# Second stage of an attention and feed-forward kernel: the first tile's transposing DMAs are issued after four of twelve weight loads

### What does this kernel compute?

```python
def reference(x, ctx_4096, L0_ffn_route_w, L0_ffn_A, L0_ffn_Bw,
              L1_ffn_W, L1_ffn_b, L1_ffn_A, L1_ffn_B, L1_ffn_gate_w, L1_ffn_gate_b):
    # x, ctx_4096: (8, 512, 2048) f32, so 4096 rows of 2048
    x = x + _L0_xattn_ref(_layernorm(x, axis=-1), ctx_4096, ctx_4096)
    x = x + _L0_ffn_ref(_layernorm(x, axis=-1), L0_ffn_route_w, L0_ffn_A, L0_ffn_Bw)
    x = x + _L1_xattn_ref(_layernorm(x, axis=-1), ctx_4096)
    # the last stage, the one that the change touches:
    x = x + _L1_ffn_ref(_layernorm(x, axis=-1), L1_ffn_W, L1_ffn_b, L1_ffn_A, L1_ffn_B,
                        L1_ffn_gate_w, L1_ffn_gate_b)
    return x

def _L1_ffn_ref(hidden_states, W, b, A, B, gate_w, gate_b):   # W: (2048, 2048), A: (64, 2048)
    out = jnp.einsum('bsd,od->bso', hidden_states, W) + b
    x = hidden_states.reshape(-1, d_in)
    probs = softmax(x @ gate_w.T + gate_b)                     # 4 ranks: 8, 16, 32, 64
    routing_weights, selected = jax.lax.top_k(probs, 1)
    routing_weights = routing_weights / jnp.sum(routing_weights, axis=-1, keepdims=True)
    ...                     # of the four LoRA products x A[:r]^T B[:, :r]^T the selected one
    return out + final.reshape(bsz, seq, -1)
```

### What was edited?

SP's program in pass B is put in another order: loads 0 to 3 (the second quarter of the weight), the gate bias, then tile 0's two transposing DMAs (the only DMAs in the stage of slot -1; slot -2 has none), then the constants `b_up` and `bias`, then loads 4 to 11, and then the stages from slot 0 on. No DMA is added or taken away, and the other engines' programs are the same.

```diff
         def _(sp):
-            for g in range((NQ - 1) * DC // 4):
+            def load_w(g):
 
                 q, c = divmod(4 * g + DC, DC)
                 if g >= 4:
...
                 sp.dma_start(wt.raw(4 * g, 4),
                              w[c * P:(c + 4) * P, q * Q:(q + 1) * Q].rearrange("(a p) n -> p a n", p=P)
                              ).then_inc(w_loaded[g % 4], 16)
-                if g == 1:
-                    sp.dma_start(gb_sb[:], gate_b).then_inc(gb_loaded, 16)
-                if g == 3:
-                    for row in (0, MAXR):
-                        sp.dma_start(stage_up[row:row + MAXR, :], b_up).then_inc(const_loaded, 16)
-                    for row in (BIAS_HIGH, BIAS_LOW):
-                        sp.dma_start(stage_bias[row:row + 1, :], bias).then_inc(const_loaded, 16)
...
-            schedule(sp, stages)
+            for g in range(4):
+                load_w(g)
+            sp.dma_start(gb_sb[:], gate_b).then_inc(gb_loaded, 16)
+            stages(Slot(-1))
+            for row in (0, MAXR):
+                sp.dma_start(stage_up[row:row + MAXR, :], b_up).then_inc(const_loaded, 16)
+            for row in (BIAS_HIGH, BIAS_LOW):
+                sp.dma_start(stage_bias[row:row + 1, :], bias).then_inc(const_loaded, 16)
+            for g in range(4, (NQ - 1) * DC // 4):
+                load_w(g)
+            for s in range(0, tiles):
+                stages(Slot(s))
```

### What does the profiler show before the change?

How to read it: one execution, slowest core, us unless ns; L and a number is a source line. 1 busy time by engine, 2 the same in 40 slices (tenths; PEclk the granted TensorE clock), 3 DMA queues, 4 the chain that set the end, 5 groups by cost and what they waited for, 6 DMA issues and landing times. The chain is left out here.

```text
span 3029.9 us, 40923 instructions
## 1 busy us (share of the span) xinstructions
PE 2815.4 (93%) x17088; PEld 1615.5 (53%) x17088; DVE 1584.6 (52%) x3380; ACT 985.1 (33%) x1509; POOL 158.2 (5%) x619
## 2 busy tenths in 40 slices
PE   3889899998989999899838999999999999999999
PEld 2666566666666566566413444444444444444444
DVE  5887878888787878878536222222222222222221
ACT  4555536465464545534315101101101111110110
POOL 0000000000000000000000000000000000000000
PEclk7999999999999999999969999999999999999999
DMA  7224224152432425124172223222322322322321
GB/s 280 76 98 174 84 100 186 70 209 76 156 123 96 167 93 209 50 98 167 56 229 56 70 61 79 76 68 66 84 70 56 84 70 56 84 70 58 82 61 37
DMA packets 191870, 309.51 MB, mean 102 GB/s; under 512 B 137731, under 2 KB 137731, under 8 KB 166659
## 3 DMA queue, kind: packets, MB, share of 16 engines
q1 hardware_dynamic: 191686, 306.89, 30.7%
HBM read 206.20 MB, written 67.11 MB: 90 GB/s over the span
## 5 line engine op out<-in xcount | busy, mean ns | idle before, releaser
L185 PE MATMUL bw_bank<-wt,lnT 128*128 128x512 f16 x4608 | 1012.9, 380 | 3.0 <-DVE wt L172 3.0
L185 PEld LDWEIGHTS bw_bank<-wt,lnT 128*128 128x128 f16 x4608 | 450.9, 98 | 545.3 <-DVE wt L172 5.0
L1231 DVE SCALAR_TENSOR_TENSOR xt<-bw_bank,unscale,xt 128x512 f32<-128x512 f32 x128 | 93.2, 749 | 791.2 <-PE bw_bank L1343 791.2
L185 PE MATMUL w_bank<-ctxN,probT 128*128 128x512 f16 x1536 | 338.7, 380 | 2.7 <-DVE probT L627 1.4
L185 PE MATMUL bw_bank<-w,lnT 128*128 128x512 f16 x1536 | 337.4, 380 | 0.0
L1185 ACT ACTIVATE gate<-gate,small 128x4 f32<-128x4 f32 x32 | 9.5, 297 | 965.8 <-DVE small L1256 965.8
L185 PEld LDWEIGHTS w_bank<-ctxN,probT 128*128 128x128 f16 x1536 | 149.6, 98 | 199.0 <-DVE probT L627 14.6
L185 PEld LDWEIGHTS bw_bank<-w,lnT 128*128 128x128 f16 x1536 | 148.3, 98 | 174.2 <-issue 1.0
L1309 DVE TENSOR_TENSOR ln_half<-ln,ln_half 128x1024 f16<-128x1024 f32 x64 | 78.4, 1225 | 211.9 <-ACT ln_half L1207 211.7
L185 PE MATMUL t_bank<-ctxT,ln3T 128*128 128x512 f16 x768 | 170.7, 379 | 5.1 <-DVE expT L627 3.2
L185 PE MATMUL t_bank<-w,ln3T 128*128 128x512 f16 x768 | 171.0, 379 | 3.8 <-DVE expT L627 3.8
(11 more groups left out here) (158 smaller groups left out, 3246.0 us busy)
## 6 DMA issues: line engine op xcount, KB each, us to landing
xt<-x SPq DMA_DIRECT2D x64, 1024.0 KB, 6.9
crow<-c_rows SPq DMA_DIRECT2D x32, 1024.0 KB, 4.9
ctxN<-c_rows SPq DMA_DIRECT2D x32, 1024.0 KB, 5.4
x<-xt SPq DMA_DIRECT2D x32, 1024.0 KB, 3.9
out<-xt SPq DMA_DIRECT2D x32, 1024.0 KB, 4.8
w<-c_cols SPq DMA_DIRECT2D x16, 1024.0 KB, 9.2
ctxT<-c_cols SPq DMA_DIRECT2D x16, 1024.0 KB, 9.0
ln2T<-w SPq DMA_DIRECT2D x32, 512.0 KB, 6.0
```

The costliest lines, as they stand in the source:

```text
L185: last = nc.tensor.matmul(dst, left(hl, c), right(hr, c), start=(c == 0 and n == 0), stop=(stop and c == blocks - 1 and n == 2))
L1231: nc.vector.scalar_tensor_tensor(part, wbank.bank("main", slot, k)[:], unscale[:, 0:1], part, ALU.mult, ALU.add).then_inc(wbank.sem("main" ...
```

### How fast was the old version?

| what | value |
|---|---|
| median of 3 runs | 3032.45 us (3031.37 to 3034.21) |
| the profiled execution, its own time | 3031.66 us |
| span of the profile | 3029.9 us, 40923 instructions |
| PE (TensorE matmul) busy | 2815.4 us, 93% of the span |
| DVE / ACT / POOL busy | 1584.6 / 985.1 / 158.2 us |
| chain that ended last, by engine | PE 46%, DMA 1%, DVE 1%, ACT 1% |
| weight loads `wt<-w` in pass B | 12 of 1024.0 KB, issued from 1526.4 to 1557.4 us |

### What did the forecast say?

The prediction took the chain from the first tile's transposes through the gate, weight splits and TensorE to bound the kernel: 3032.45 - 19.7 = 3012.8 us, predicted as 3013 us, between 3006 and 3021.

### What happened to the run time?

The kernel now needs 0.72% less time.

The changed kernel takes 3011.2 us (median of 4 runs, 3009.77 to 3012.21) against 3032.91 us for the kernel before beside it; the ratio is 0.9928, with a 95% interval of 0.9911 to 0.9945. That is 21.7 us less. The profiled executions differ by 20.5 us in span (3029.9 and 3009.4 us).

What follows compares the result with a forecast made beforehand.

Steps and rivals of the forecast that it cites:

- The place: At the seam of the passes TensorE waits for the first tile's transposes until 1572.39 us; time won there comes off the end.
- The sum: Second transpose of the first tile lands at 1546.05 + 2.2 + 4.4 = 1552.7 us, 19.7 us earlier; total 3012.8 us.
- The empty queue: Four loads ahead landed by 1541.41 us, so the first transpose's issue takes half of 4.41 us, against 10.21 us before.
- SP's earlier turn: SP reaches the first tile's transposes before 1546 us; before the change it issued the first at 1557.77, after the twelfth load.
- The room for the loads moved behind: Eight loads, 8.4 MB at 334 GB/s, take 25 us, about 1554 to 1580; the second weight quarter's split begins at 1587.
- The risk: Loads beside the first products: two or three 10 us stalls on the chain between 1553 and 1580 give about 3038 us.

### Why was the prediction right?

The main cause of the measured outcome: before the change tile 0's two transposes came, in the program of SP (the SyncE queue that issues these DMAs), behind eight weight loads that nothing needed yet, and waited first for SP's turn and then until the DMA engines had moved the last of them; after it they find the DMA engines free and land 20.51 us earlier (1551.88 instead of 1572.39 us), and all that follows in the pass keeps its distance to that landing (1452.36 us before, 1452.37 us after). The span fell by 20.5 us, the median from 3032.91 to 3011.2 us.

**The place.** The forecast took the landing of the first tile's transposes as what starts pass B's chain. Six of seven traces, with landings from 1550.8 to 1577.5 us, have 1452.35 to 1452.37 us from there to VectorE's last instruction. In the seventh, whose transposes are issued ahead of all twelve loads, the gate bias landed 12.6 us after the transposes and VectorE waited for it; that kernel took 3018.59 us.

**The sum.** The forecast was 19.7 us, from a landing at 1552.7 (first transpose issued at 1546.05, 2.2 us for the issue, 4.4 us to the landing), and the span gives 20.5. What was measured divides into three terms: SP reaches the transposes 12.76 us earlier (1545.01, not 1557.77); from there to the second transpose's start it is 2.11 us instead of 10.26, which is 8.15 us; and the second transpose lands 4.76 us after its start and not 4.36, which takes 0.40 us back. The forecast had the first start at 1546.05, when DVE has finished the low half; but the first transpose moves the high half, and ACT has that ready at 1545.0. This 1.04 us is the term that was mis-sized; the 0.4 us by which the landing took longer than forecast hid part of it. The rest of the distance between 3013 and 3011.2 us is not more than the scatter of the runs (3009.77 to 3012.21).

**The empty queue.** The forecast had the four loads ahead landed before the transposes are issued, so that the issue would be short. The traces show it by steps: the first issue takes 2.06 us with none of the loads left (the DMA engines moved nothing between 1542 and 1545), 5.79 us with eight loads ahead, and 10.21 us with twelve, the last of them still under way in both; it ended 10.7 and 10.6 us after that last load had been issued. With eight ahead the kernel took 3016.41 us.

**What was only half right.** The forecast took the gain from two things, SP's earlier turn and the empty queue. With the old order of loads on SP and the transposes issued by ACT on its own queue, at 1545.24 us and so with no turn to wait for, they landed at 1577.50 and the kernel took 3036.37 us. With the same issue by ACT but no loads beside it they landed at 1550.82, and it took 3011.64 us. It is the DMA engines that count; the turn in SP's program matters because it decides what the engines already have to do. The late turn was itself a wait for loads: before the change SP issued the twelfth load, and with it the transposes, only when the eighth had landed, at 1557.34. The Trainium skill's page "DMA: Bandwidth & Descriptors", section "Issuing engines are not separate DMA queues", says that transfers issued by different engines run on the same 16 DMA engines and interleave; these two runs agree.

**The room for the loads moved behind.** The forecast had the eight loads behind the transposes move from 1554 to 1580, and the first split of the quarter that they bring first at 1587. They were issued from 1551.99 on, the DMA engines ran at 385 GB/s while TensorE was fully busy, and the split began on VectorE at 1586.56 us. No compute engine waited for a weight load.

**The risk.** The forecast feared that the 10 us in which GpSimd stands before tile 0's first step came from the full queue and would hit other engines now that loads run beside the products. It hit none: from the landing on, the pass took as long as in the kernel before, whose weight loads were through by then (1452.37 against 1452.36 us). With the transposes put ahead of all loads, and so no load under way, GpSimd still stood 7.11 us, so most of it is not the loads' doing.

**The constants.** With `b_up` and the bias back ahead of the transposes the kernel took 3011.87 us and the landing stayed at 1551.87: their new place has no part in the gain.

### What carries over to other kernels?

Look for the DMA that starts a stage's chain and ask what the DMA engines already have to do when it is issued: put ahead of it only what must land before the first work, and the rest behind. Another queue does not do that: issued by ACT beside the loads the transposes started at once, and the second took 25 us longer than with the DMA engines free. Move the small loads with care as well: with the transposes ahead of all loads, 2 KB behind four loads of 1 MB took 11.65 us to land and cost more than the better place of the transposes had won. In the changed kernel the same 2 KB, also behind four loads, took 11.5 us, but they landed about 14 us before VectorE's first step that needs them.

### What did the runs show of the hardware?

**A transpose beside loads on another queue.** Two transposes issued by ACT took 5.37 us (the second, start to landing) with the DMA engines free and 30.80 us beside SP's loads, which is worse than waiting in SP's queue behind them. The DMA queues of the kernel whose transposes ACT issues beside the loads, between 1540 and 1580 us (queue, kind: packets, MB, share of 16 engines), q10 being ACT's:

```profile
q1 hardware_dynamic: 4536, 10.40, 77.1%
q10 hardware_dynamic: 4160, 1.05, 14.5%
```

A transpose's packets are small: 1.05 MB in 4160 packets is 252 bytes each, against 2.3 KB in q1. While both queues had work, each got the same number of packets, whatever the size; between 1552 and 1569 us of the same trace:

```profile
q1 hardware_dynamic: 2934, 5.84, 89.1%
q10 hardware_dynamic: 2934, 0.74, 19.4%
```

With as many packets as the loads the transposes moved an eighth of the bytes. 2934 of each over 16 engines in 17 us is a pair of packets every 93 ns on each engine; at that pace the 260 packets that each engine has of the transposes would take 24 us, an estimate from these rows. It does not give the whole 30.80 us: between 1545 and 1550 only 81 packets of the transposes went, and the last 717, after 1570, went beside a load of the next rows of x; why the first 5 us moved so little is open. The Trainium skill's page "DMA: Bandwidth & Descriptors", section "Queues, rings and completion order", says that each DMA engine goes round the queues that have work, one packet at a time. The equal counts agree; whether what the profile counts as a packet is the page's packet no run here shows.

**GpSimd's stop.** Between its last memset and its first arithmetic of pass B GpSimd stood 9.9 to 10.7 us in the six kernels that had weight loads under way then, and 7.11 us in the one that had not (the transposes ahead of all loads). In pass A (the first three stages) it has stops of the same kind, without a cause that the profile names (five in the kernel before, 34.6 us together, 7.1 us the longest):

```profile
POOL shift L465 <- issue: 34.6, 5, 7.1
```

The Trainium skill's page "GPSIMD Engine Reference", section "2.1 Instruction dispatch", states about 6 us for the first call of freshly loaded code. 7.11 us is near it; that code loading is the cause was not tried here. Of these 10 us, 7.7 us (1529.67 to 1537.37 in the trace after) now stand at the head of the chain of pass B.
